# Attention loop: scores and row maximum issued one step ahead, ScalarE's exponential ahead of the preceding step's high copies

## What was changed

ScalarE issues the exponential of step n before the high copies of step n-1. TensorE issues the scores of step n+1 in iteration n, and VectorE the maximum of step n+1; iteration 0 takes both step 0 and step 1. Nothing else changes: the same instructions on the same operands, three slots as before, and the scores of step k still wait for the low part of step k-3 (`lo_ready.at(b, n - 3)` in `pe_score`).

```diff
 # ScalarE
             def turn(b, more):
                 for n in range(STEPS + 1):
+                    if n < STEPS:
+                        act_exp(act, b, n)
                     if n >= 1:
                         split_high(act, b, n - 1)
-                    if n < STEPS:
-                        act_exp(act, b, n)
 # TensorE
             def turn(b, more):
                 for n in range(STEPS + 2):
-                    if n < STEPS:
-                        pe_score(pe, b, n)
+                    if n == 0:
+                        pe_score(pe, b, 0)
+                    if n + 1 < STEPS:
+                        pe_score(pe, b, n + 1)
                     if 1 <= n <= STEPS:
                         pe_turn(pe, b, n - 1)
 # VectorE
             def turn(b, more):
                 for n in range(STEPS + 2):
-                    if n < STEPS:
-                        dve_max(dve, b, n)
+                    if n == 0:
+                        dve_max(dve, b, 0)
+                    if n + 1 < STEPS:
+                        dve_max(dve, b, n + 1)
                     if n >= NT + 2 and (n - 3) % NT == NT - 1:
                         dve_norm(dve, b, (n - 3) // NT)
```

## What the kernel has to compute

```python
h = _L0_tok_ref(x, ...)                      # (8, 525, 192), the tokens of highest score, in order
# attention: 12 heads of 16
attn_scores = jnp.einsum('bhtd,bhsd->bhts', q, k)
rel_scores = jnp.einsum('bhtd,tsd->bhts', q, rel_emb)        # rel_emb by clipped distance, -16 .. 16
attn = jax.nn.softmax((attn_scores + rel_scores) * scale, axis=-1)
out = jnp.einsum('bhts,bhsd->bhtd', attn, v)
h = h + out @ out_w.T + out_b
# then: h = h + two layers of cubic splines on layernorm(h)
```

## Baseline

| | |
|---|---|
| measured, median of 3 | 3140.21 us (3113.41 to 3157.06) |
| span of the profiled execution | 3126.2 us |
| busy in the span: PE, PEld | 2304.3 us (74%), 1676.7 us (54%) |
| busy: DVE, ACT, POOL | 2398.2 us (77%), 1431.5 us (46%), 979.5 us (31%) |
| mean granted TensorE clock | 0.844 |
| exponential, one | 696 ns, x480, and 200 ns for its accumulator's read |
| row maximum, one | 695 ns, x480 |
| transposes, one piece | 307 ns, x2400 |

### Its profile

One profiled execution on the slowest core, in us unless ns is written; L12 is line 12 of the kernel. 1 busy time (PEld: TensorE's weight loads), 2 busy tenths in 40 slices (PEclk: granted clock), 3 DMA queues, 4 the chain that ended last, 5 costly groups with the idle time before them and its releaser, 6 DMA issues. The chain is left out here.

```text
span 3126.2 us, 50589 instructions
## 1 busy us (share of the span) xinstructions
PE 2304.3 (74%) x18416; PEld 1676.7 (54%) x18416; DVE 2398.2 (77%) x3292; ACT 1431.5 (46%) x2874; POOL 979.5 (31%) x587
## 2 busy tenths in 40 slices
PE   1122688979897879897838796978878687787856
PEld 1122576767676767676625554545545454554534
DVE  6982576767677767676757899888888889888886
ACT  4232475757565757565633333333333333333332
POOL 1333111111111111111013444445445443545444
PEclk9556796989688979688959998989889898998978
DMA  4454435263526363626220000000000000000000
GB/s 133 110 155 82 102 94 121 82 129 92 121 77 132 93 127 92 123 80 126 67 107 1 5 8 5 11 0 11 0 11 8 4 11 0 11 7 0 8 1 12
DMA packets 216610, 184.31 MB, mean 59 GB/s; under 512 B 19781, under 2 KB 212246, under 8 KB 215206
## 3 DMA queue, kind: packets, MB, share of 16 engines
q1 hardware_dynamic: 210289, 176.79, 23.5%
q0 software_dynamic: 4608, 4.66, 0.5%
q10 hardware_dynamic: 1525, 0.31, 0.1%
HBM read 105.74 MB, written 75.93 MB: 58 GB/s over the span
## 5 line engine op out<-in xcount | busy, mean ns | idle before, releaser
L1356 PE MATMUL L<-W2S,E 128*128 128x384 f16 x2112 | 629.8, 369 | 260.1 <-DVE E L1449 240.7
L1530 POOL TENSOR_TENSOR Q<-Q,QQ 128x1536 f32<-128x1536 f32 x66 | 432.1, 6547 | 509.0 <-ACT Q L1506 509.0
L1358 PE MATMUL L<-W2S,E 128*128 128x192 f16 x2112 | 570.6, 271 | 0.0
L806 ACT ACTIVATE PTH<-S 105x384 f16<-105x384 f32 (+1 forms) x960 | 333.0, 388 | 357.5 <-PE S L640 353.3
L640 PE MATMUL S<-ident,P 128*105 128x128 f32 (+1 forms) x2400 | 416.3, 307 | 94.1 <-ACT P L789 91.5
L1356 PEld LDWEIGHTS L<-W2S,E 128*128 128x128 f16 x2112 | 229.8, 109 | 463.1 <-DVE E L1449 266.9
L836 DVE TENSOR_REDUCE nmax<-S 128x1 f32<-128x525 f32 (+1 forms) x480 | 333.5, 695 | 180.9 <-PE S L628 162.2
L814 DVE SCALAR_TENSOR_TENSOR PTL<-S,PTH 105x640 f16<-105x640 f32 (+1 forms) x480 | 335.2, 698 | 152.9 <-ACT PTH L806 147.4
L640 PEld LDWEIGHTS S<-ident,P 128*105 128x105 f32 (+1 forms) x2400 | 327.4, 196 | 135.6 <-ACT P L789 75.4
L1335 PE MATMUL L<-E,W1S 128*128 128x384 f16 x1056 | 353.0, 334 | 45.2 <-DVE E L1449 45.2
L1336 PE MATMUL L<-E,W1S 128*128 128x384 f16 x1056 | 353.1, 334 | 0.0
(11 more groups left out here) (195 smaller groups left out, 4236.4 us busy)
## 6 DMA issues: line engine op xcount, KB each, us to landing
skew_dram<-U SPq DMA_DIRECT2D x96, 400.0 KB, 4.5
Z<-skew_dram SPq DMA_DIRECT2D x96, 400.0 KB, 3.5
QKS<-parts_dram SPq DMA_DIRECT2D x288, 98.4 KB, 5.0
parts_dram<-XP SPq DMA_DIRECT2D x24, 590.6 KB, 7.4
ST<-in_L_ffn_w_dram SPq DMA_DIRECT2D x4, 1536.0 KB, 18.8
ST<-in_L_ffn_w_dram SPq DMA_DIRECT2D x2, 3072.0 KB, 17.3
w_dram<-W2S SPq DMA_DIRECT2D x2, 3072.0 KB, 13.7
W2S<-w_dram SPq DMA_DIRECT2D x2, 3072.0 KB, 13.5
```

The costliest lines, as they stand in the source:

```text
L806: ins = nc.scalar.activation(turned_tile(PTH, n, m, j0, j1), turned_tile(S, n, m, j0, j1), ACT.Copy, scale=PSCALE)
L1356: nc.tensor.matmul(L2[:, o:o + 2 * D], E[:, m % 2, 0, k, t], w, start=(m == 0 and k == 0), stop=False)
L1358: last = nc.tensor.matmul(L2[:, o + D:o + 2 * D], E[:, m % 2, 1, k, t], W2S[:, :, m * CP + k, 0, :], start=False, stop=last_k)
L1530: nc.gpsimd.tensor_tensor(Q2[:, :, :], Q2[:, :, :], QQ[:, :, :], ALU.mult).then_inc(q3_ready, 1)
```

## Measured

Change in run time: +19.0%.

The kernel became slower: 3741.06 us median (3732.31 to 3745.02), against 3135.39 us before (3113.41 to 3157.06; a fourth run has joined the three of the table above); ratio 1.1905, 95% interval 1.1845 to 1.1965.

The account below looks back on a forecast made before the run. A ring through low part, scores, transposes and high copies bounds the attention loop: about 2.77 us plus 0.2 to 0.25 for VectorE's jobs, about 3.0 a step, 1,440 us, 200 more than before; kernel 3,335 us, range 3,240 to 3,425.

Parts of the forecast that it names:

- TensorE's legs of the ring: Attention loop: transposes to high copies 0.61 us and scores to transposes 0.64 us, parts of the 2.97 us round.
- the ring: Attention loop: low part, scores, transposes, high copies, once per step; 2.97 us, about 2.77 with narrow tiles.
- VectorE's other work between high copies and low part: Attention loop: normalisation and next-batch jobs, on the path where they outlast transposes and high copies; 0.2 to 0.25 us a step.
- Putting the exponential first opens that ring: ScalarE in the attention loop: exponential, transposes, high copies, next exponential sets the pace; the swap opens it; no separate size.
- The way to the other side: Attention loop: low part done before PE reaches scores; step towards 2.4 us, kernel near 3,055 us; faster by over 2%: 0.04.

## Review

### Why the prediction was right in its direction and wrong in its size

The forecast was slower, 3,335 us with 3,240 to 3,425 as its range; the kernel took 3,741 us.

**The cause of the slowdown: foreseen.** The forecast said that scores n+1, asked for one step early, wait for the low part of n-2, since there are only three slots for scores, that the transposes of n-1 stand behind them on TensorE, and that low part, scores, transposes and high copies so form a ring (each waits for the one before, and the first for the last) that is run once per step. The trace shows it: TensorE idle for 348 us in all before the scores until a low part was done, where before the change no such wait was among those of its scores; 2.97 us from one step's transposes to the next at the full clock where no other work of VectorE lay between (25 steps; the forecast had summed 2.97), against 2.25 before; and scores that started 0.99 us ahead of the low part's end before and 0.04 us behind it after. With scores and maximum ahead and ScalarE's old order the kernel took 3,752 us in a single run, all of the loss; with the transposes issued ahead of the scores 3,477 us, 264 us less than the full change. The time was still 10.5% above the one before, as the maximum of n+1, which needs the late scores, stands ahead of the low part of n-1 on VectorE: low part, scores, maximum, low part is a ring as well, and the granted clock in the loop was still 0.70.

**The step that failed: TensorE's legs of the ring, 0.61 us from transposes to high copies and 0.64 us from scores to transposes.** These are the parts of the ring that TensorE works through, at the size the forecast gave them. Both were read from rows at the full clock, and the sum kept that clock. But with the ring TensorE waits in most steps (370 waits for the low part in 480 steps), and its granted clock in the attention loop fell from 0.85 to 0.60. Over all steps the two legs measured 0.93 and 0.94 us. That is 0.62 us a step more than summed, some 280 us over 457 steps: the larger part of the 406 us by which the forecast was short. Full tiles (128 rows) took 3.17 us a step at 2.4 GHz and 4.15 us at 1.2 GHz. That the clock is a cause and doesn't just go along was shown by work without use: with four matmuls added per step, which nobody reads, the clock rose to 0.91 and the kernel was 159 us faster (3,582 us); with two, 0.78 and 3,639 us, and there the full tiles at 2.4 GHz (194 steps) had the two legs at 0.62 and 0.65 us, the sizes of the forecast. The Trainium skill, page "TensorE: Matmul & The Clock Gate", Part 1, says that "the default state is throttled, and activity releases the throttle". The traces agree in the direction: 0.60 as changed, 0.78 and 0.91 with two and four matmuls added per step. Whether it was the idle time as such that brought the clock down is not shown: the runs added work, and the kernel before has a stretch of 40 us at 1.2 GHz in which TensorE was busy for 98%. Before the change the clock already was not at its full level throughout, and the profile showed that; the forecast should have asked what a new wait of TensorE would do to it.

**Two smaller terms.** VectorE's other work between high copies and low part (jobs for the neighbouring batches, normalisations) was put on the ring at 0.2 to 0.25 us a step; the wait from high copies to low part averaged 0.43 us, so about 0.39 beyond the handover of 0.04 from one engine to the other. It had been 0.42 before as well, but off the path. That is some 0.16 us a step, about 70 us. And the edges between batches, 13 to 14 us for a step there, were left out when 3.0 us was multiplied by 480: seven of them, some 10 us each beyond a usual step, again about 70 us.

**How the loss divides.** Of the 1.34 us that a step gained away from the edges (2.44 to 3.78), the ring at the full clock explains 0.7 to 0.9: full tiles at the full clock took 2.40 us before and 3.17 after, and 3.34 in the kernel with two added matmuls, where these stood off the ring. The rest is put down to the lower clock. About three fifths for the ring and two fifths for the clock is an estimate, worked out from these means. The times of whole kernels bound it only loosely: 159 us came back with the clock although work was added on the ring, so the clock is worth at least that; and with two matmuls added to both kernels 426 us stayed between them, with the clocks still 0.17 apart. The exact split stays open.

**"Putting the exponential first opens that ring": it closed another.** The forecast meant the ring of exponential, transposes, high copies and next exponential; that opening it gains time is shown by no run. With ScalarE's swap alone the kernel took 3,336 us, 6.1% slower than before. The next exponential needs a maximum that stands behind the low part on VectorE, which needs the high copies, which now wait for this exponential: exponential, high copies, low part, maximum, 2.94 us a turn. With the maximum moved ahead of the low part as well, this ring is gone, and the full change and the change without the swap take the same time (3,741 and 3,752 us). The swap thus has no part in the loss of the full change, as far as that single run shows, but by itself it costs.

**The way to the other side**, that the low part would mostly be done before TensorE reaches the scores, did not come about: the high copies cannot start earlier while their transposes wait behind the scores, and the scores started only after the low part had ended, by 0.04 us on average.

### What to carry to other kernels

With k slots and work that is asked for one step earlier, count again which release it waits for, and then what stands behind that wait in the same engine's order: if the release itself depends on it, the pipeline has shrunk to one step, however "far ahead" it looks. Go round every engine's order for each half of a reorder, as each half can close a ring that the other opens. And when a ring makes TensorE wait in most steps, price its legs on the ring at the lower clock too: here the clock fell from 0.85 to 0.60 with the waits, and that cost more than the error of any other term.

### What the runs showed that I had not expected

- TensorE was busy for 15.74 of 20 us in a stretch granted 0.50, and for 17.33 of 20 us in one granted 1.00, in the same loop: busy time grows as the clock falls, so the busy share alone doesn't tell the level. In the slower stretch the gaps before the scores were about 1 us each. The kernel before goes further: in this stretch of 40 us TensorE was busy for 39.37 us, at a granted clock of 0.50 (window, its length, busy us and count of PE, PEld, DVE, ACT and POOL, granted clock, DMA share, GB/s):

```profile
511.00:551.00 40.00, 39.37 (x297) 32.84 (x295) 30.39 (x55) 23.07 (x61) 8.12 (x20) 0.50 0.28 83
```

- Work without use can pay: four added matmuls per step made a kernel of 3,741 us 159 us faster, while two in the kernel before, with a clock of 0.85, cost 2.4%.
